# A two-layer attention and feed-forward kernel: the explicit order lists of all engines and of the loads are laid out anew

## What was changed

Every list is permuted: loads, spills and fetches on SyncE, and the calls of TensorE, ScalarE, VectorE and GpSimd. No call is added or removed, no function body and no buffer changes. Shown are the loads, the spills and fetches, and parts of the lists of ScalarE and TensorE; those of GpSimd and VectorE are left out.

```diff
 
             x_load(0)
             key_load()
+            ident_load()
             x_load(1)
-            ident_load()
             x_load(2)
+            kr_load(0)
             gain_load()
             w_load(0)
             qr_load(0)
+            x_load(3)
             kcq_load(0)
-            kr_load(0)
-            x_load(3)
+            w_load(1)
+            w_load(2)
+            wo_load(0)
             qr_load(1)
+            kr_load(1)
+            wq_load(0)
+            qr_load(2)
+            kr_load(2)
             kcq_load(1)
-            wq_load(0)
+            wo_load(1)
             wq_load(1)
-            w_load(1)
-            wo_load(0)
-            kr_load(1)
-            wo_load(1)
-            w_load(2)
-            qr_load(2)
+            w_load(3)
+            kcq_load(2)
+            wo_load(2)
+            wd_load()
+            wo_load(3)
+            wq_load(2)
+            rope_key_load()
+            qr_load(3)
             index_load()
-            kcq_load(2)
-            w_load(3)
-            qr_load(3)
-            wq_load(2)
-            wo_load(2)
-            rope_key_load()
-            kr_load(2)
+            wq_load(3)
+            kr_load(3)
             kcq_load(3)
-            kr_load(3)
-            wq_load(3)
-            wo_load(3)
-            wd_load()
 
             sp.wait_ge(fT, NP)
             sp.wait_ge(fN, NP)
...
             spill(0)
             fetch(0)
             spill(1)
+            spill(2)
+            fetch(1)
             router_load()
-            expert_load(0)
-            fetch(1)
-            expert_load(1)
-            spill(2)
-            expert_load(2)
             fetch(2)
             spill(3)
             down_load(0)
+            expert_load(0)
+            expert_load(1)
             fetch(3)
             spill(4)
+            expert_load(2)
+            down_load(1)
+            expert_load(3)
             fetch(4)
+            expert_load(4)
+            expert_load(5)
             spill(5)
-            expert_load(3)
+            expert_load(6)
             spill(6)
             fetch(5)
-            down_load(1)
-            expert_load(4)
-            expert_load(5)
+            down_load(2)
             fetch(6)
             spill(7)
-            down_load(2)
-            expert_load(6)
             expert_load(7)
+            down_load(3)
             fetch(7)
             spill(8)
             fetch(8)
-            down_load(3)
             spill(9)
+            down_load(4)
+            spill(10)
+            down_load(5)
             fetch(9)
-            spill(10)
...
             w_high(0)
             kv_high(1)
             out_high(1)
+            sim_normalise(0)
             fold_out("G0")
-            sim_normalise(0)
             ln_normalise(2)
+            kvT_high(1)
             sim_softmax(0)
+            fold_out("T0")
             ln_high(2)
-            kvT_high(1)
-            sim_normalise(1)
             ln_normalise(3)
             fold_out("G1")
+            sim_normalise(1)
             w_high(1)
-            fold_out("T0")
+            w_high(2)
             out_high(2)
             ln_high(3)
             ln_normalise(4)
+            sim_softmax(1)
             fold_out("M0")
-            sim_softmax(1)
             ln_high(4)
             fold_out("N0")
+            fold_out("T1")
             out_high(3)
             sim_normalise(2)
-            fold_out("T1")
             fold_out("G2")
...
+            pt_high(7)
             context_out(6)
-            pt_high(7)
+            m_high(0)
             ln_high(12)
             exponential(18)
             exponential(19)
             context_out(7)
+            q_high(3, 0)
             pt_high(8)
-            q_high(3, 0)
+            m_high(1)
             exponential(20)
             exponential(21)
             context_out(8)
-            m_high(0)
-            m_high(1)
             pt_high(9)
             exponential(22)
+            m_high(2)
+            m_high(3)
             q_high(3, 1)
             exponential(23)
-            m_high(2)
             pt_high(10)
+            q_high(3, 2)
             exponential(24)
-            q_high(3, 2)
+            context_out(9)
             pt_high(11)
-            context_out(9)
             exponential(25)
             context_out(10)
             exponential(26)
             ln_high(13)
-            q_high(3, 3)
             exponential(27)
             context_out(11)
             pt_high(12)
             exponential(28)
-            m_high(3)
...
             keep_busy(4)
             keep_busy(5)
             keep_busy(6)
+            keep_busy(7)
             kv_product(0)
-            keep_busy(7)
             keep_busy(8)
             ln_transpose(0)
+            keep_busy(9)
             kvT_product(0)
-            keep_busy(9)
             keep_busy(10)
             out_product(0)
             ln_transpose(1)
             sim_product(0)
             kv_product(1)
             out_product(1)
+            kvT_product(1)
             fold("G0")
+            keep_busy(11)
+            sim_product(1)
             fold("T0")
+            ln_transpose(2)
             fold("G1")
-            kvT_product(1)
-            sim_product(1)
-            ln_transpose(2)
-            keep_busy(11)
             keep_busy(12)
+            fold("T1")
             keep_busy(13)
             out_product(2)
             ln_transpose(3)
             keep_busy(14)
             fold("M0")
-            fold("T1")
             sim_product(2)
...
             moe_up(0)
             context(15)
+            act_transpose(0)
             moe_up(1)
-            act_transpose(0)
             attn_out(3, 0)
-            act_transpose(1)
             attn_out(3, 1)
             moe_gate(2)
+            ln_transpose(14)
+            act_transpose(1)
             moe_up(2)
+            moe_down(0)
             moe_gate(3)
-            moe_down(0)
             act_transpose(2)
+            moe_down(1)
             moe_up(3)
-            ln_transpose(14)
-            moe_down(1)
+            ln_transpose(15)
             moe_gate(4)
             act_transpose(3)
             moe_up(4)
-            ln_transpose(15)
+            moe_down(2)
             moe_gate(5)
-            moe_down(2)
             act_transpose(4)
             moe_up(5)
             moe_down(3)
```

More of the change, by code:

```diff
@@ L531, in _ @@
             scale(0)
+            scale(1)
             ln(10)
+            scale(2)
             rope(1, 0)
-            scale(1)
-            scale(2)
+            rope(1, 1)
             scale(3)
-            rope(1, 1)
             scale(4)
+            ln(11)
             rope(1, 2)
-            ln(11)
+            scale(5)
             rope(1, 3)
-            scale(5)
             scale(6)
+            scale(7)
+            scale(8)
             rope(2, 0)
-            scale(7)
+            scale(9)
             rope(2, 1)
-            scale(8)
-            scale(9)
             rope(2, 2)
@@ L780, in _ @@
             silu(0, 0)
+            fold_out("N3")
             sim_normalise(3)
             w_high(3)
-            fold_out("N3")
             silu(0, 1)
+            silu(1, 0)
+            fold_out("T2")
+            ln_normalise(5)
             fold_out("M1")
-            ln_normalise(5)
-            silu(1, 0)
+            silu(1, 1)
+            ln_high(5)
+            fold_out("M2")
+            magnitude(0, 0)
+            magnitude(0, 1)
+            fold_out("T3")
+            silu(2, 0)
@@ L788, in _ @@
             fold_out("G4")
-            fold_out("T2")
-            fold_out("M2")
+            sim_softmax(3)
+            magnitude(1, 0)
+            ln_normalise(6)
             fold_out("N4")
[L792 to L801, removed]
-            silu(2, 1)
-            ln_high(6)
@@ L804, in _ @@
[L804 to L807, removed]
-            silu(3, 0)
[L809 to L814, removed]
+            fold_out("M3")
+            magnitude(1, 1)
+            ln_high(6)
+            silu(2, 1)
+            silu(3, 0)
             fold_out("T4")
             fold_out("M4")
+            magnitude(2, 0)
@@ L817, in _ @@
+            silu(3, 1)
+            magnitude(2, 1)
+            fold_out("G5")
+            silu(4, 0)
+            fold_out("N5")
+            magnitude(3, 0)
+            magnitude(3, 1)
+            fold_out("G6")
             silu(4, 1)
+            silu(5, 0)
+            ln_normalise(7)
+            fold_out("T5")
+            silu(5, 1)
             ln_high(7)
[L819 to L822, removed]
+            fold_out("M5")
@@ L823, in _ @@
             magnitude(4, 0)
             magnitude(4, 1)
-            fold_out("G7")
             ln_normalise(8)
-            silu(5, 1)
-            fold_out("M5")
-            magnitude(5, 0)
+            fold_out("N6")
             fold_out("T6")
             ln_high(8)
+            magnitude(5, 0)
+            magnitude(5, 1)
             silu(6, 0)
```

(320 more changed lines are left out.)

23 lines of the change are left out of this document (10 added, 13 removed).

## The program it belongs to

```python
# x (4, 256, 256), ctx (4, 256, 64), all float32; LN = layer norm without gain
kv   = ctx @ W_k.T + b_k
sim  = LN((LN(x) @ kv) @ kv.T * scale) * gamma + beta      # over the 256 keys
x    = x + softmax(sim)
h    = silu(LN(x) @ w_gate) * (LN(x) @ w_up)               # 1024 wide
h    = keep the 2 largest of each 4 by magnitude
x    = x + h @ w_down
# multi-head latent attention, 16 heads: q through Wq, w_kc_q, W_qr; k through rope and W_kr
x    = x + (softmax(q k^T) kv_rope  folded through w_kc_kv, Wo)
# 8 groups of experts (weights picked by dominant_experts), router softmax, top 8 of 32
x    = x + sum_g w[g] * ((silu(x gate_g) * (x up_g)) @ down_g)
```

## The kernel as it stood

| | |
|---|---|
| median of 3 runs | 319.89 us (318.1 to 321.55) |
| profiled execution | 318.9 us |
| its span | 317.1 us |
| TensorE matmul, busy | 306.4 us, 97% |
| VectorE, ScalarE, GpSimd, busy | 76%, 60%, 34% |
| moved by DMA | 35.06 MB |
| first gate matmul of the feed-forward | starts at 31.50 us |

### One profiled run, no edit

The page is one execution under the profiler, slowest core; times in us unless marked ns, Lnnn a source line. Parts: engine busy times, 40 slices in busy tenths (PEclk is TensorE's granted clock), DMA queues, the critical chain, the costliest instruction groups (busy, mean ns, idle before and its releaser), DMA issues.

```text
span 317.1 us, 6680 instructions
## 1 busy us (share of the span) xinstructions
PE 306.4 (97%) x2344; PEld 268.6 (85%) x2344; DVE 239.5 (76%) x562; ACT 189.2 (60%) x493; POOL 109.0 (34%) x230
## 2 busy tenths in 40 slices
PE   8887999999999999999999999999999999999995
PEld 8666889998989988987787978787778889999994
DVE  3887979692968989788967777787886467978763
ACT  2559777534333445378884687867876734666641
POOL 1253230020121434659747566474744100100000
PEclk9979999999999999999999999999999999999999
DMA  6999992000000200455354775434436200000001
GB/s 179 240 316 294 343 274 98 0 3 0 3 0 2 83 3 0 158 163 157 122 160 157 182 201 173 163 102 161 145 137 195 68 0 1 19 18 19 17 33 35
DMA packets 26479, 35.06 MB, mean 111 GB/s; under 512 B 7116, under 2 KB 20877, under 8 KB 26318
## 3 DMA queue, kind: packets, MB, share of 16 engines
q1 hardware_dynamic: 26446, 34.63, 36.8%
HBM read 25.19 MB, written 9.44 MB: 109 GB/s over the span
## 4 chain that ended last, share of the span: by engine, by line
PE 82%; POOL 5%; DVE 3%; DMA 3%; ACT 2%; issue 2%; SPq 2%; POOLq 0%; DVEq 0%; ACTq 0%
PE bank L1519 32%; PE bank L1753 9%; PE bank L1673 9%; PE bank L1743 7%; PE bank L1710 7%; PE bank L1723 4%; PE bank L1806 4%; DMA kcqT<-in_kcqT 3%; POOL P L509 3%; PE bank L1633 2%; PE bank L1809 2%; PE bank L1793 2%; PE bank L1610 1%; PE bank L1543 1%; PE bank L1596 1%
## 5 line engine op out<-in xcount | busy, mean ns | idle before, releaser
L509 POOL TENSOR_SCALAR P<-P,rowrcp 128x256 f32<-128x256 f32 x128 | 61.4, 498 | 47.2 <-DVE rowrcp L1172 46.8
L707 ACT ACTIVATE P<-bank,negmax 128x256 f32<-128x256 f32 x128 | 58.9, 477 | 25.2 <-PE bank L1723 13.6
L1176 DVE TENSOR_REDUCE negmax<-bank 128x4 f32<-128x1024 f32 x32 | 38.4, 1207 | 3.0 <-PE bank L1710 3.0
L1519 PE MATMUL bank<-XH,WH 128*128 128x256 f32 x128 | 37.7, 295 | 0.0
L1519 PE MATMUL bank<-XL,WH 128*128 128x256 f32 x128 | 36.2, 283 | 0.0
L1519 PE MATMUL bank<-XH,WL 128*128 128x256 f32 x128 | 36.2, 283 | 0.0
L1743 PE MATMUL bank<-PT,KVN 128*64 128x256 f32 x256 | 31.2, 385 | 0.5 <-ACT ctx L696 0.5
L1753 PE MATMUL bank<-NN,ctx 128*128 128x256 f32 x128 | 29.5, 383 | 0.0
L1673 PE MATMUL bank<-wd,hb 128*128 128x256 f32 x128 | 29.0, 381 | 0.0
L707 ACT ACTIVATION_READ_ACCUMULATOR P<-bank,negmax 128x1 f32 x128 | 26.8, 209 | 0.0
L1753 PEld LDWEIGHTS bank<-NN,ctx 128*128 128x128 f32 x128 | 23.7, 190 | 3.6
(11 more groups left out here) (149 smaller groups left out, 790.6 us busy)
## 6 DMA issues: line engine op xcount, KB each, us to landing
spill_area<-T SPq DMA_DIRECT2D x16, 512.0 KB, 2.9
PT<-spill_area SPq DMA_DIRECT2D x64, 128.0 KB, 2.9
stage<-in_wgu SPq DMA_DIRECT2D x4, 512.0 KB, 13.0
wq<-in_wq SPq DMA_DIRECT2D x4, 512.0 KB, 12.2
woT<-in_woT SPq DMA_DIRECT2D x4, 512.0 KB, 12.1
kcqT<-in_kcqT SPq DMA_DIRECT2D x4, 384.0 KB, 11.2
stageM<-in_gup SPq DMA_DIRECT2D x16, 96.0 KB, 2.7
X<-in_x SPq DMA_DIRECT2D x4, 256.0 KB, 4.1
```

Source lines behind the costliest of these rows:

```text
L509: last = pool.tensor_scalar(at, at, rowrcp[:, u % 4, h:h + 1], 1.0, ALU.mult, ALU.mult)
L707: last = act.activation(Pb[1][:, h, :] if u % 2 else Pb[0][:, :, :, h, :], at, ACT.Exp, bias=negmax[:, u % 4, h:h + 1], accum_out=rowsum[: ...
L1176: dve.tensor_reduce(negmax[:, u % 4, :], bank[:, 2 * (u % 2):2 * (u % 2) + 2, :].rearrange("p a (h s) -> p (a h) s", h=2), AX.X, ALU.max, ...
L1519: last = pe.matmul(dst, a, m, start=(n == 0), stop=(n == 3 * len(pairs) - 1))
```

## Forecast, written ahead of the run

TensorE was taken to set the time from about 30 us. Early terms summed to about -0.4 us and later lists to -0.5 us, so 319.9 - 0.9 = 319.0 us, range 315.5 to 321.8.

## Measured

New time over old: 0.9906, so faster.

| | before | after |
|---|---|---|
| median of 10 runs each | 319.23 us (318.10 to 321.55) | 316.65 us (316.16 to 317.49) |
| ratio after to before, 95% interval | | 0.9906 (0.9879 to 0.9932) |
| profiled execution, its span | 318.9 us, 317.1 us | 316.16 us, 314.4 us |
| TensorE not busy in the span | 317.1 - 306.4 = 10.7 us | 314.4 - 306.6 = 7.8 us |

The new order is 0.9% faster. TensorE's busy time is the same, so the span lost only idle time of TensorE.

A forecast was written before the change was run, and what follows sets the result against it.

The forecast's parts named there:

- an earlier XN: Start: the fourth normalisation goes ahead of the second batch's simn, taking most of the transposes' 1.4 us wait; -1.4 us.
- a freed softmax: Start: the first softmax's normalisation no longer follows the first fold's copy on ScalarE; -0.5 us.
- a later kcqT: Start: krB's first part and the fourth x block load ahead of kcqT, so the first fold waits longer; +1 us.
- a rounding put ahead: Start: a second gate-weight rounding of about 1 us precedes the XN feeding the first gate products; +0.5 us shows.
- only TensorE's gaps count: Whole kernel: no instruction changes, so only gaps where TensorE is not busy can shrink or grow.
- the later lists would give 0.5 us, mostly in the expert stage: After the start: lists mostly swap neighbours where TensorE is full; -0.5 us, mostly from the expert stage's layer norm moved forward.
- The way to slower that was named: Expert weights' rounding ahead of exponential(18) waits for loads, ScalarE stands 3 to 4 us; 323.5 us; slower by over 1%: 0.17.

## Afterwards

### Why the prediction had the right side and too small a size

The main cause of the 0.9% (319.23 to 316.65 us) is that TensorE, which sets the time from about 30 us on, is held up less in two places. The first is the start, up to the first feed-forward product: the new load list together with the new beginnings of the lists took 318.31 against 319.99 us alone (ratio 0.9944). More than half of that appears to be the clock, which fell in some executions after a gap that the new start does not have. The second is the entry to the attention. The later lists gave 0.3% alone (318.46 against 319.99 us, ratio 0.9968, interval 0.9936 to 1.0001); their trace shows 1.49 us gained, 0.92 of it at that entry. The two ratios multiply to 0.9912, beside 0.9906 measured for the whole change.

The forecast, 319.9 to 319.0 us, had the side right, but its gain of 0.9 us was a third of the 2.6 us measured. Of its four early terms (an earlier XN, a freed softmax, a later kcqT, a rounding put ahead) the first did not act as described and the last had the wrong sign, and the clock was left out; that they summed to a gain was partly luck.

- **That only TensorE's gaps count** held for the two profiled executions: its busy time stayed (306.4 and 306.6 us) and its idle time fell from 10.7 to 7.8 us. What it left out is that the same products take longer at a lower clock, with no gap to see. A lead or lag at the first gate product reached the last product nearly unchanged: with the new start alone the lag behind the kernel before was 0.17 us at both.
- **That kcqT would come later and cost 1 us** was right on the wait and wrong on its price. TensorE's wait for kcqT grew from 0.82 to 1.84 us, but the first softmax's normalisation no longer stood behind the first fold's copy on ScalarE, and went from 16.08 to 15.06 us all the same. Counted from the first transposes that is 7.63 us after 8.05, a gain of 0.42 us where the forecast had 0.5; with the new start alone it was 8.08 us, no gain. The freeing counts as what it prevents: with the load list alone, where the normalisation does stand behind that copy, it went to 18.14 us and the kernel took 321.07 us.
- **That the earlier XN would save 1.4 us** mistook what would come next. XN of the fourth norm came 3.0 us earlier (24.70 to 21.69) and the wait vanished, but its transposes started only 0.65 us earlier. Of that, 0.60 us stood at the first norm's transposes already and was chance: ahead of those TensorE does the same work in both kernels without a gap, and between 4 and 6 us it did 20 filler instructions in the execution after and 14 in the one before. Executions whose lists began alike started their first products anywhere from 5.84 to 7.01 us. The rest is 0.05 us, because TensorE's own list, at half clock until about 24 us and with one more fold step in front, now held the transposes. What that fold step cost there was saved behind them.
- **The larger price of that wait was missed: the clock.** In one execution with the old start, the granted clock fell from 1.00 to 0.50 right after the 1.4 us gap and stayed there to about 33 us; the first gate product came at 34.15 instead of 31.50 us. The Trainium skill, page "TensorE: Matmul & The Clock Gate", section "Part 1: The HAM clock gate", states that an idle TensorE drops from 2.4 to 1.2 GHz, and that the number of matmuls that a kernel starts with at the low level differs from run to run. These rows agree with the first (0.50 is 1.2 GHz), and the pace of the fillers at the start (20 and 14 between 4 and 6 us) agrees with the second. From the first transposes to the first gate product, the two executions profiled with the new start took 22.82 and 23.14 us. With the old start two took 23.48 and 23.20 us, where the clock stayed at 1.00 after the gap, and two 25.86 and 25.83 us, where it was 0.50 to 0.57 from 26 to 32 us. Of 25 executions of the kernel before, 7 had a mean clock of 0.984 and took 320.93 to 321.71 us; five at 0.995 took 318.33 to 318.57. Six filler products in that gap, and nothing else, took the median from 320.13 to 319.18 us, with the fastest time where it was (318.31 against 318.33) and no execution under a mean clock of 0.989. The kernel after has no such gap and none of its ten executions is under 0.989. So some 1.0 us of the start's 1.7 us is the clock's, an estimate from these medians; the spread of the first three times (318.1 to 321.55 us) was a sign of it that the prediction did not read.
- **That the second gate-weight rounding put ahead would cost 0.5 us** had the wrong sign. Both roundings ran from 23.80 to 25.80 us, ahead of outS; the single one before ran from 25.84 us and held back outS, whose product was done at 24.41 us, to 26.95 us. The fifth XN came 1.25 us earlier, 0.65 of it beyond the lead at the first transposes. That depends on the loads: with the new beginnings of the lists on the old loads, ScalarE stood 3.70 us for that block of weights and the kernel took 323.87 us. The Trainium skill, same page, section "Architectural detail: the array is 16× 32×32, not 1× 128×128", states that ScalarE and VectorE run strictly in order. This trace agrees, as an outS copy of 0.36 us stood behind that wait.
- **That the later lists would give 0.5 us, mostly in the expert stage,** was the term most wrongly sized, and in the wrong place. In the trace of the later lists alone they gave 1.5 us: 0.2 in the feed-forward, 0.92 from scores(5) to scores(9), 0.25 up to scores(31), and 0.1 in the expert stage. Before, queries(1,1) waited 0.51 us for QL with little work in front and probs_transpose(2) 0.21 us for GpSimd; after, down(3,1), 3.6 us of work that waits for nothing there, stands between queries(1,0) and queries(1,1). The kernel before with the new order of all four engines in this stretch alone gained the same 0.92 us there. Without GpSimd's part it lost: the transposed probabilities waited 4.0 us for a scaling that stood behind a layer norm on GpSimd, and the kernel took 324.74 us.
- **The way to slower that was named,** ScalarE standing 3 to 4 us for the expert weights ahead of exponential(18), did not occur: in the profile after, the first rounding of those weights starts at 187.66 us with no wait for a transfer before it.

How the 0.25 us between scores(9) and scores(31) splits over calls stays open, and so does how the direct gain of the start (0.6 us by the fastest executions, 317.72 against 318.33) splits over its terms.

### What to carry to other kernels

Where one engine is full from some point on, look for its gaps ahead of that point and at the hand-over between stages, and put there work that waits for nothing. An order of calls on one engine is only as good as the orders of the others and of the loads: here the loads alone, the lists alone and three engines without the fourth were slower (321.07, 323.87 and 324.74 us), while the complete start gained 0.6%, and the complete entry to the attention 0.92 us in its trace. Before a lead between two traces is put down to an edit, look where it first shows: here 0.60 us of it stood ahead of all work that the edit moved. When repeated times of one kernel fall into groups, compare the mean granted clock of the executions before pricing a gap by its length.

### What was not expected of the hardware

- A gap of 1.4 us on TensorE was followed by a clock of 0.50 for some 7 us in one execution and by 1.00 in another, with the same lists up to there (busy 0.56 and 0.57 of 2 us).
- In the kernel after, a lower mean clock did not go with a longer time: its executions at 0.989 took 316.16 to 316.73 us, those at 0.994 and 0.995 took 316.43 to 317.49. Why stays open.
- The fillers ahead of the first product, though TensorE did them without a gap, ended between 6.09 us (the kernel after) and 7.19 us (the new start alone) with the same work in front: 20 of them ran between 4 and 6 us in one and 11 in the other. The clock column, and with it the mean clock, reads 1.00 in both. That 1.1 us was still there at the first gate product (30.25 and 31.67 us).
